# Small VectorE operations in other forms, and the score scale folded into weights, in a two-block attention and expert kernel

### What is the reference?

```python
scores = jnp.einsum('bqh,bkh->bqk', Q_char, K_sub) * scale        # scale = 1/16
char2sub = jnp.einsum('bqk,bkh->bqh', jax.nn.softmax(scores, axis=-1), V_sub)
scores2 = jnp.einsum('bqh,bkh->bqk', Q_sub, K_char) * scale
sub2char = jnp.einsum('bqk,bkh->bqh', jax.nn.softmax(scores2, axis=-1), V_char)
...
probs = jax.nn.softmax(x @ router_w.T + router_b, axis=-1)         # 8 experts
top1, weights = argmax(probs), max(probs)
y = expert_w[top1] @ x + expert_b[top1]
x = x + tanh(g_ffn[0]) * y * weights
...
x = x + tanh(g_xattn[1]) * attention_16_heads(layernorm(x), ctx)
x = x + tanh(g_ffn[1]) * experts_top2(layernorm(x))
```

### What was edited?

- The scale 1/16 of the scores goes into the centred weights (a second operation in an instruction that is there already), so the scaling of the negated row maximum (`sm` by 1/16) is gone and the exponential takes the maximum itself as its bias.
- The negated maximum of the router's logits is a reduction of the logits, no longer a scaling of the result of `max`.
- The integer copy of the slot numbers is a second reduction (a maximum, into the integer tile) of the same products.
- The gate's factor tanh(g) moves from the gates into the eviction of the expert tiles: `y_out` multiplies where it copied.
- Scratch of the block table (`alA`, `alB`, `alJ`, `blk`) is in the PSUM bank of the ranks; `rest` and `inside` stay in SBUF.

```diff
             def exps(i, b):
-                w.wait_ge(v_sb, 2 * b + i + 1)
+                w.wait_ge(v_nmax, 2 * b + i + 1)
...
-                    last = e.activation(P1[i][:, t, :], o[:, t * 256:(t + 1) * 256], ACT.Exp, bias=s[:, 2 + t:3 + t], scale=1.0 / 16,
+                    last = e.activation(P1[i][:, t, :], o[:, t * 256:(t + 1) * 256], ACT.Exp, bias=s[:, t:t + 1],
...
             def center(i):
-                    e.tensor_scalar(m[:, k * 256:(k + 1) * 256], m[:, k * 256:(k + 1) * 256], s[:, 2 + k:3 + k], None, ALU.add).then_inc(v_cen, 1)
+                    e.tensor_scalar(m[:, k * 256:(k + 1) * 256], m[:, k * 256:(k + 1) * 256], s[:, 2 + k:3 + k], 1.0 / 16, ALU.add, ALU.mult).then_inc(v_cen, 1)
...
             def row_max(i, b):
                 e.tensor_reduce(s[:, 0:2], ps("sc", b, i).rearrange("p (a n) -> p a n", a=2), AX, ALU.max, negate=True).then_inc(v_nmax, 1)
-                w.wait_ge(v_nmax, n)
-                e.tensor_scalar(s[:, 2:4], s[:, 0:2], 1.0 / 16, None, ALU.mult).then_inc(v_sb, 1)
...
+                if name == "B":
+                    e.tensor_reduce(nmx[:, :], l[:, :, :], AX, ALU.max, negate=True).then_inc(v_nmx, 1)
                 w.wait_ge(v_top[name], 2 * b + 1)
-                if name == "B":
-                    e.tensor_scalar(nmx[:, :], mx8[:, :, 0], -1.0, None, ALU.mult).then_inc(v_nmx, 1)
...
             def slots(b):
                 e.tensor_reduce(slf[:, i - 1:i + 1], slA[:, :, :], AX, ALU.add).then_inc(v_slot, 1)
-                w.wait_ge(v_slot, n + 2)
-                e.tensor_copy(slot[:, g, i - 1:i + 1], slf[:, i - 1:i + 1]).then_inc(v_slot, 1)
+                e.tensor_reduce(slot[:, g, i - 1:i + 1], slA[:, :, :], AX, ALU.max).then_inc(v_slot, 1)
...
             def alloc(g):
+                bank, at = ps("rank", last), 4 * E
+                alA = bank[:, at:at + MAXT * E].rearrange("p (a e) -> p a e", e=E)
...
-                e.scalar_tensor_tensor(out=sel[0:2 * E, g, 0:tiles], in0=blk[:, 0, 0:tiles], scalar=end_block, in1=blk[:, 1, 0:tiles], op0=ALU.is_lt,
+                e.scalar_tensor_tensor(out=sel[0:2 * E, g, 0:tiles], in0=blk[:, 0:tiles], scalar=end_block, in1=inside[:, 0:tiles], op0=ALU.is_lt,
...
-                e.tensor_tensor(alB[:, 3, :], alB[:, 1, :], alB[:, 0, :], ALU.subtract).then_inc(v_tile, 1)
+                e.scalar_tensor_tensor(out=alB[:, 2, :], in0=alB[:, 1, :], scalar=-float(LIMS), in1=rest[:, :], op0=ALU.add, op1=ALU.add).then_inc(v_tile, 1)
...
             def y_out(n):
-                e.tensor_copy(ys[:, n % NT, :], ps("moe", n)[:, 256:512]).then_inc(v_ys, 1)
+                w.wait_ge(a_tg, 1)
+                e.tensor_scalar(ys[:, n % NT, :], ps("moe", n)[:, 256:512], tg[:, 2:3], None, ALU.mult).then_inc(v_ys, 1)
...
             def gate_B(b):
-                e.reciprocal(rsB[:, :, 1], rsB[:, :, 0]).then_inc(v_gat, 1)
-                w.wait_ge(v_gat, 2 * b + 1)
-                e.tensor_scalar(gatB[:, b, :], rsB[:, :, 1], tg[:, 2:3], None, ALU.mult).then_inc(v_gat, 1)
+                e.reciprocal(gatB[:, b, :], rsB[:, :, 0]).then_inc(v_gat, 1)
```

More of the change, by code:

```diff
@@ L111, in flamingo @@
         sel = sb("sel", [128, NG, MAXT], F32R)
-        blk = sb("blk", [2 * E, 2, MAXT])
+        inside = sb("inside", [2 * E, MAXT])
         neg1 = sb("neg1", [128, 128], F32R)
@@ L132, in flamingo @@
         place = sb("place", [128, NG, max(ROWT)], U32)
-        alA = sb("alA", [128, MAXT, E])
-        alB = sb("alB", [128, 5, E])
-        alJ = sb("alJ", [128, MAXT])
+        rest = sb("rest", [128, E])
         slA = sb("slA", [128, 2, E])
@@ L253, in flamingo @@
         t_vc, a_vc, v_vc = sem("t_vc"), sem("a_vc"), sem("v_vc")
-        t_sc, v_nmax, v_sb, a_exp, v_rcp, a_P = (sem(n) for n in ("t_sc", "v_nmax", "v_sb", "a_exp", "v_rcp", "a_P"))
+        t_sc, v_nmax, a_exp, v_rcp, a_P = (sem(n) for n in ("t_sc", "v_nmax", "a_exp", "v_rcp", "a_P"))
         t_PT, a_PT, v_PT, t_PV, a_cf, a_cs, p_cs = (sem(n) for n in ("t_PT", "a_PT", "v_PT", "t_PV", "a_cf", "a_cs", "p_cs"))
@@ L1341, in top_exp @@
                 w.wait_ge(v_nmx, b + 1)
-                w.wait_ge(v_gat, 2 * b)
+                w.wait_ge(v_gat, b)
                 for t in range(2):
@@ L2142, in alloc @@
                 tile_j = tab[0:2 * E, E * LIMS + E * E:E * LIMS + E * E + tiles]
+                bank, at = ps("rank", last), 4 * E
+                alA = bank[:, at:at + MAXT * E].rearrange("p (a e) -> p a e", e=E)
+                at += MAXT * E
+                alB = bank[:, at:at + 4 * E].rearrange("p (a e) -> p a e", e=E)
+                at += 4 * E
+                alJ, blk = bank[:, at:at + MAXT], bank[0:2 * E, at + MAXT:at + 2 * MAXT]
                 a64, aj, ar = alA[:, 0:E, :], alA[0:2 * E, 0:tiles, :], alA[:, 0:r, :]
@@ L2157, in alloc @@
                 e.tensor_tensor(a64, row(alB[:, 0, :]).broadcast_to([128, E, E]), upto, ALU.mult).then_inc(v_tile, 1)
-                e.tensor_scalar(alB[:, 2, :], alB[:, 0, :], -1.0, float(LIMS), ALU.mult, ALU.add).then_inc(v_tile, 1)
+                e.tensor_scalar(rest[:, :], alB[:, 0, :], -1.0, float(LIMS), ALU.mult, ALU.add).then_inc(v_tile, 1)
                 w.wait_ge(v_tile, n + 4)
@@ L2163, in alloc @@
                 w.wait_ge(v_tile, n + 6)
-                e.tensor_tensor(aj, aj, row(alB[0:2 * E, 2, :]).broadcast_to([2 * E, tiles, E]), ALU.mult).then_inc(v_tile, 1)
+                e.tensor_tensor(aj, aj, row(rest[0:2 * E, :]).broadcast_to([2 * E, tiles, E]), ALU.mult).then_inc(v_tile, 1)
                 w.wait_ge(v_tile, n + 7)
@@ L2168, in alloc @@
                 e.tensor_tensor(tile_b[:, g, 0:tiles], alJ[0:1, 0:tiles], tile_j[0:1, :], ALU.add).then_inc(v_tile, 1)
-                e.tensor_tensor(blk[:, 0, 0:tiles], alJ[0:2 * E, 0:tiles], tile_j, ALU.add).then_inc(v_tile, 1)
+                e.tensor_tensor(blk[:, 0:tiles], alJ[0:2 * E, 0:tiles], tile_j, ALU.add).then_inc(v_tile, 1)
                 w.wait_ge(v_tile, n + 10)
-                e.tensor_scalar(blk[:, 1, 0:tiles], blk[:, 0, 0:tiles], first_block, -1.0, ALU.is_ge, ALU.mult).then_inc(v_tile, 1)
+                e.tensor_scalar(inside[:, 0:tiles], blk[:, 0:tiles], first_block, -1.0, ALU.is_ge, ALU.mult).then_inc(v_tile, 1)
                 w.wait_ge(v_tile, n + 11)
-                e.scalar_tensor_tensor(out=sel[0:2 * E, g, 0:tiles], in0=blk[:, 0, 0:tiles], scalar=end_block, in1=blk[:, 1, 0:tiles], op0=ALU.is_lt,
+                e.scalar_tensor_tensor(out=sel[0:2 * E, g, 0:tiles], in0=blk[:, 0:tiles], scalar=end_block, in1=inside[:, 0:tiles], op0=ALU.is_lt,
                                        op1=ALU.mult).then_inc(v_tile, 1)
-                e.tensor_tensor(alB[:, 3, :], alB[:, 1, :], alB[:, 0, :], ALU.subtract).then_inc(v_tile, 1)
+                e.scalar_tensor_tensor(out=alB[:, 2, :], in0=alB[:, 1, :], scalar=-float(LIMS), in1=rest[:, :], op0=ALU.add, op1=ALU.add).then_inc(v_tile, 1)
                 w.wait_ge(v_tile, n + 13)
-                e.scalar_tensor_tensor(out=alB[:, 4, :], in0=alB[:, 3, :], scalar=-128.0, in1=lim[:, :, 0], op0=ALU.mult, op1=ALU.add).then_inc(v_tile, 1)
+                e.scalar_tensor_tensor(out=alB[:, 3, :], in0=alB[:, 2, :], scalar=-128.0, in1=lim[:, :, 0], op0=ALU.mult, op1=ALU.add).then_inc(v_tile, 1)
                 w.wait_ge(v_tile, n + 14)
-                e.tensor_tensor(ar, oh[:, g, 1:r + 1, :], row(alB[:, 4, :]).broadcast_to([128, r, E]), ALU.mult).then_inc(v_tile, 1)
+                e.tensor_tensor(ar, oh[:, g, 1:r + 1, :], row(alB[:, 3, :]).broadcast_to([128, r, E]), ALU.mult).then_inc(v_tile, 1)
                 w.wait_ge(v_tile, n + 15)
@@ L2191, in y_out @@
                     w.wait_ge(v_bo, 3)
-                e.tensor_copy(ys[:, n % NT, :], ps("moe", n)[:, 256:512]).then_inc(v_ys, 1)
+                w.wait_ge(a_tg, 1)
+                e.tensor_scalar(ys[:, n % NT, :], ps("moe", n)[:, 256:512], tg[:, 2:3], None, ALU.mult).then_inc(v_ys, 1)
             def gate_B(b):
                 w.wait_ge(a_rex, b + 1)
-                w.wait_ge(a_tg, 1)
-                e.reciprocal(rsB[:, :, 1], rsB[:, :, 0]).then_inc(v_gat, 1)
-                w.wait_ge(v_gat, 2 * b + 1)
-                e.tensor_scalar(gatB[:, b, :], rsB[:, :, 1], tg[:, 2:3], None, ALU.mult).then_inc(v_gat, 1)
+                e.reciprocal(gatB[:, b, :], rsB[:, :, 0]).then_inc(v_gat, 1)
             def add_moe(b):
                 w.wait_ge(d_yg[b % 2], 32 * (b // 2 + 1))
-                w.wait_ge(v_gat, 2 * b + 2)
+                w.wait_ge(v_gat, b + 1)
                 for t in range(2):
```

### Where does the old version spend its time?

The page is one execution under the profiler, slowest core; times in us unless marked ns, Lnnn a source line. Parts: engine busy times, 40 slices in busy tenths (PEclk is TensorE's granted clock), DMA queues, the critical chain, the costliest instruction groups (busy, mean ns, idle before and its releaser), DMA issues.

```text
span 500.1 us, 11125 instructions
## 1 busy us (share of the span) xinstructions
PE 462.4 (92%) x3918; PEld 409.0 (82%) x3918; DVE 357.5 (71%) x897; ACT 337.5 (67%) x691; POOL 271.5 (54%) x339
## 2 busy tenths in 40 slices
PE   3999999998999979698967899999999999999996
PEld 3899999998999869677735498798897978888896
DVE  6677766998656668984647978677584877974585
ACT  3588897776686624345264898797768778588843
POOL 2426564584614477673576858648494556412355
PEclk9999999999999985699889899999999999999999
DMA  6689910011468425799635260310603303000001
GB/s 189 211 285 316 315 44 2 23 63 64 130 179 260 139 82 151 248 272 307 199 111 189 63 213 4 130 46 2 194 2 90 127 22 132 23 4 22 1 23 42
DMA packets 41975, 61.51 MB, mean 123 GB/s; under 512 B 5198, under 2 KB 22976, under 8 KB 41920
## 3 DMA queue, kind: packets, MB, share of 16 engines
q1 hardware_dynamic: 36064, 52.67, 32.9%
q0 software_dynamic: 1536, 4.20, 2.6%
q10 hardware_dynamic: 4320, 3.93, 2.3%
HBM read 26.21 MB, written 17.43 MB: 87 GB/s over the span
## 4 chain that ended last, share of the span: by engine, by line
PE 73%; DVE 6%; issue 6%; ACT 4%; SPq 3%; DMA 3%; POOL 3%; ACTq 0%; POOLq 0%; DVEq 0%
PE psum L389 16%; PE psum L391 14%; PE psum L390 14%; PE psum L627 6%; PE psum L615 4%; PE psum L598 4%; PE psum L396 4%; PE psum L557 3%; DMA xs<-slots_d 2%; SPq L3084 2%; ACT PT L1388 2%; PE psum L567 1%; PE psum L635 1%; PE psum L430 1%; PE psum L546 1%
## 5 line engine op out<-in xcount | busy, mean ns | idle before, releaser
L2268 DVE TENSOR_REDUCE mpad<-psum 128x4 f32<-128x1024 f32 x64 | 76.6, 1219 | 19.1 <-PE psum L598 16.8
L1388 ACT ACTIVATE PT<-psum 128x1024 f32<-128x1024 f32 x64 | 63.9, 1025 | 18.7 <-PE psum L615 13.1
L2807 POOL TENSOR_TENSOR wA<-stage,wA 128x512 fp32r<-128x512 f32 x32 | 41.3, 1291 | 49.3 <-ACT wA L1435 46.6
L2337 DVE SCALAR_TENSOR_TENSOR xall<-psum,gat,xall 128x256 f32<-128x256 f32 x112 | 47.1, 475 | 10.5 <-PE psum L391 5.9
L389 PE MATMUL psum<-wB,wA 128*128 128x256 f32 x128 | 39.1, 305 | 0.0
L2753 POOL TENSOR_SCALAR nm<-mv 128x2 f32<-128x2 f32 x32 | 7.7, 241 | 57.1 <-DVE mv L2012 46.9
L389 PE MATMUL psum<-x4h,wB 128*128 128x256 f32 x128 | 37.7, 295 | 0.0
L627 PE MATMUL psum<-PT,vv 128*32 128x256 f32 x512 | 35.6, 396 | 1.1 <-ACT PT L1388 1.1
L390 PE MATMUL psum<-wB,wA 128*128 128x256 f32 x128 | 35.9, 281 | 0.0
L391 PE MATMUL psum<-wB,wA 128*128 128x256 f32 x128 | 35.8, 280 | 0.0
L390 PE MATMUL psum<-x4l,wB 128*128 128x256 f32 x128 | 35.7, 279 | 0.0
(11 more groups left out here) (285 smaller groups left out, 1743.4 us busy)
## 6 DMA issues: line engine op xcount, KB each, us to landing
st<-parts SPq DMA_DIRECT2D x48, 256.0 KB
wt<-exp_d SPq DMA_DIRECT2D x30, 256.0 KB, 2.9
slots_d<-ys SPq DMA_DIRECT2D x3, 2304.0 KB
stage<-mats_d SPq DMA_DIRECT2D x21, 256.0 KB, 3.4
cx<-ctx_d SPq DMA_DIRECT2D x16, 256.0 KB, 3.3
xs<-slots_d SPq DMA_DIRECT2D x30, 128.0 KB, 2.9
y_d<-ys ACTq DMA_DIRECT2D x30, 128.0 KB, 3.0
qr<-qp SPq DMA_DIRECT2D x28, 128.0 KB
```

Source lines behind the costliest of these rows:

```text
L1388: e.activation(PT[:, i:i + 2, :, :].rearrange("p a k n -> p (a k n)"), ps2("ST", b, j).rearrange("p a n -> p (a n)"), ACT.Exp, scale=0.25) ...
L2268: e.tensor_reduce(mpad[:, :, 0:16].rearrange("p t (o a) -> p t o a", a=8)[:, :, :, j], ps2("max", b, j).rearrange("p o (t n) -> p t o n", ...
L2337: e.scalar_tensor_tensor(out=xall[:, b, t, :], in0=ps("dn", b, x)[:, t * 256:(t + 1) * 256], scalar=gat[:, b % 2, t, x:x + 1], in1=xall[:, ...
L2807: e.tensor_tensor(hlo[:, i, :], stage[:, n % 4, :], hh[:, i, :].bitcast(F32), ALU.subtract).then_inc(h_lo, 1)
```

### How fast was the old version?

| what | value |
|---|---|
| median of 3 runs | 502.68 us (500.36 to 503.84) |
| the profiled execution, its own time | 501.37 us |
| span in the profile | 500.1 us |
| PE (TensorE) busy | 462.4 us, 92% |
| DVE (VectorE) busy | 357.5 us, 71%, 897 instructions |
| ACT (ScalarE) busy | 337.5 us, 67% |
| POOL (GpSimd) busy | 271.5 us, 54% |
| chain that ended last | PE 73%, DVE 6%, issue 6%, ACT 4%, SPq 3%, DMA 3%, POOL 3% |

### Did it help?

Run time went down by 0.8%.

The changed kernel takes 498.91 us (median of 15 runs), the kernel before 503.69 us beside it (median of 15). The ratio is 0.992, 95% interval 0.9891 to 0.9949: 0.8% faster, or 503.69 x 0.008 = 4.0 us, between 2.6 and 5.5. The single profiled executions hide this: their own times are 501.13 us after and 501.37 us before, their spans 499.8 and 500.1 us. Most of what hides it lies at the start. Between 13.6 and 16 us the profile after has a TensorE that issues a 128x256 matmul every 0.21 us, where the one before issues one every 0.12 us, in work that the change does not touch. The granted clock reads 1.00 in both, so the profiles do not show why. The first exponential starts at 24.06 us after and at 21.85 us before.

The account below looks back on a forecast made before the run. The prediction took TensorE as the bound where the change acts. Chain savings of 2.7 us plus an estimated 0.6 us from freeing VectorE's queue gave 502.7 - 3.3 = 499.4 us, range 495.5 to 502.8 us.

Parts of the forecast that it names:

- The bound: First attention block: TensorE is busy 56.54 of 57.00 us, then 58.02 of 60.00; VectorE counts only where TensorE waits for it.
- a price for each instruction on the chain: VectorE instructions on the chain that ended last: removing them saves 1.17 + 0.62 + 0.7 + 0.23 = 2.7 us.
- two scalings of the row maximum: On the chain that ended last: only two of the 16 scalings stand there, saving 1.17 and 0.62 us.
- slot copy: Integer copy of the slots, once on the chain with 0.92 us: a reduction takes an estimated 0.2, saving 0.7 us.
- gate scaling: Scaling of the gates by VectorE, on the chain that ended last: its removal gives 0.23 us.
- The other 14 scalings: Row-maximum scalings in VectorE's slack beside a full TensorE: of their 10.1 us, an estimated 0.6 us reaches the end.
- The eviction: Where expert tiles follow one another: 30 evictions each an estimated 60 ns longer, 1.8 us, ending at about 504.5 us.
- The block table in PSUM: Scratch of the block table moved to PSUM: saves little on the chain, with no figure given.

### Why the time was right and its parts were not

The forecast was 499.4 us, 0.7% faster, and 498.91 us was measured, 0.8% faster (ratio 0.992, 0.9891 to 0.9949). The size, the range and the direction held. The sum behind it did not hold in its parts, so that it came out near the measured gain is in good part luck.

**The main cause.** Small VectorE scalings and copies with operands in SBUF wait while GpSimd runs a tensor operation on 128x512: a scaling of 128x2 took 0.17 us alone and 0.62 to 1.75 us beside one, and ended with it. One such wait, of 1.75 us, stood in the routing of the experts. It kept back the one-hot sums (which count the rows of each expert), so TensorE stopped once for 1.9 us near 112 us, in a stretch that it otherwise fills. The change gives every such instruction on this path a form that does not wait, and TensorE then worked 60.00 of the 60.00 us from 75 to 135 us, before 58.02. Putting back the one form of the router's maximum (a scaling of 128x2) into the changed kernel brought the time back to that of the kernel before: ratio 1.000 (0.9971 to 1.003), 501.74 us, with one instruction of 1.95 us in that place, a stop of TensorE of 1.4 us, and a fall of its granted clock behind the stop. The kernel before with the score scale, the router's maximum and the slot numbers changed, and nothing else, had the whole gain: ratio 0.9929 (0.9902 to 0.9956).

**The bound.** That TensorE bounds the first attention block was right, and that VectorE counts only where TensorE waits for it was right. From the first exponential to ScalarE's copy of the sixth sequence's transposed rows ("the block" below) the kernel before takes 150.81 us and the kernel after 147.79: 3.02 us less, of which 2.13 lie in the stretch of the routing. Behind the block the two profiles take 327.44 and 327.95 us, so no gain is seen there.

**The step that failed: a price for each instruction on the chain.** The forecast added up 1.17 + 0.62 us for two scalings of the row maximum, 0.7 us for a slot copy and 0.23 us for a gate scaling, as if each could be taken out by itself. The other 14 scalings were put into VectorE's slack, with 0.6 us for all of them. Taking out all 16 alone gave a ratio of 1.000 (0.9968 to 1.0032). One of the 14, 1.75 us long at 110.91 us, was the one that the routing waited for; the chain shows it as 0.04 us and then 1.63 us of "issue", so it was not in the sum. And with it gone the router's maximum behind it took 1.97 us instead of 0.17, TensorE still stopped for 1.5 us, and the fall of its clock behind the stop cost 1.6 us more. The wait belongs to the place in the queue beside GpSimd's work, not to the instruction that happens to pay it, so the parts do not add up: taking out the scalings alone gained nothing, and doing it together with new forms of the router's maximum and the slot numbers gained all. The 0.7 us booked for the slot copy is shown by no run, since none changes or keeps that copy by itself.

**The router's maximum** had no term in the sum, as it is 0.17 us long near 113 us in the kernel before. With its old form alone put back, nothing was left of the gain.

**The gate scaling** was booked with 0.23 us. With the gate's factor moved back into the gates, the ratio was 0.9903 (0.9872 to 0.9934) and the block 147.60 us long, 0.19 shorter, though two of its scalings waited 1.25 and 0.86 us in the routing. The scaling that was booked comes later, at 181.27 us, and 0.23 us is too little for these times to show. This term is not shown by any run.

**Outside the routing** the scaling of the row maximum does cost what the forecast thought of: put back into the changed kernel it makes the block 1.92 us longer, a reduction of the same 128x2 numbers in its place 0.75 us. So about 1.2 us goes with the wait. The 0.75 us may be one more step between maximum and exponential, but three changed kernels without a stop differ by up to 0.64 us in the block, so this is not shown. The measured times do not separate these two kernels (ratios 0.9964 and 0.996).

**The eviction**, named as the strongest way to a slower kernel, grew by 60 ns as estimated (414 to 474 ns). The forecast feared 30 times that, 1.8 us. Four of the 30 stand on the chain that ended last in the changed kernel, which makes an estimated 0.24 us. A loss is not seen: the intervals of the whole change (ratio 0.992) and of the one with the copy back (0.9903) overlap.

**The block table in PSUM** was given little, and that held: the full gain was reached without it.

What stays open: how often the clock falls behind such a stop. The profile before shows the stop of 1.9 us at a granted clock of 1.00; two kernels that kept a stop of 1.4 to 1.5 us had the clock fall behind it, and lost another 3.2 and 1.6 us there. Each is one execution, so it is not shown how much of the difference of the medians is the stop and how much the clock.

### What carries over to other kernels?

When a tiny VectorE instruction on SBUF operands has a mean far above its shortest (746 against 170 ns here), put GpSimd's timeline beside it and see whether the two end together. If they do, change the form of all such instructions on that path in one go (a reduction where there was a scaling or copy), because a single one can hand its wait to the next. Where the chain shows "issue", look into VectorE's own timeline for an instruction that was held, and judge a part by a run that takes it out of the whole, not only by one that has it alone.

### What did the runs show that was not expected?

- A stop of TensorE can cost more than its length: behind a wait of 1.4 us the granted clock was 0.54 over the next 7.1 us, and the stretch lost 4.67 us in all. Behind the kernel before's wait of 1.9 us, the clock stayed at 1.00.
- A start-up that differs: in work that is the same in both kernels, the first exponential came at 21.85 us in one profile and at 24.06 us in the other, with matmuls every 0.12 and every 0.21 us. The granted clock reads 1.00 in both. The 2.2 us are over half of the gain that was looked for, in the span of one execution.
- GpSimd's indirect DMA holds back such a scaling only in part: in the kernel before a router maximum that started 0.26 us into one (109.33 us) took 0.17 us, while the scaling that started 0.55 us into the next (110.91 us) did not end until the GpSimd operation behind it was done. How far into the DMA the scaling starts does not decide it: another router maximum of the same kernel started 0.51 us into one (102.23 us) and took 0.17 us.
